# Banded attention: K and V shifted by 16 tokens, scores and PV on smaller parts of the array

**Trace summary.** How to read it: one execution, slowest core, us unless ns; L and a number is a source line. 1 busy time by engine, 2 the same in 40 slices (tenths; PEclk the granted TensorE clock), 3 DMA queues, 4 the chain that set the end, 5 groups by cost and what they waited for, 6 DMA issues and landing times.

```text
span 2198.2 us, 69793 instructions
## 1 busy us (share of the span) xinstructions
PE 2139.0 (97%) x27150; PEld 1971.1 (90%) x27150; DVE 1735.4 (79%) x2862; ACT 1419.9 (65%) x2194; POOL 371.4 (17%) x391
## 2 busy tenths in 40 slices
PE   7699999999999999999999999999999999999997
PEld 6589999999999999999899999999999999999997
DVE  8889999998888888889877677676776767767675
ACT  0166767677676766766676767667676676766764
POOL 0011111212121121111121211112111121211211
PEclk9899999999999999999999999999999999999998
DMA  9968867777777868775455455554555545555452
GB/s 391 302 150 200 190 161 164 156 170 160 167 157 165 169 153 170 157 168 136 112 130 135 124 135 132 124 136 122 137 130 125 139 121 136 128 128 139 122 133 81
DMA packets 766803, 338.22 MB, mean 154 GB/s; under 512 B 544512, under 2 KB 745888, under 8 KB 762656
## 3 DMA queue, kind: packets, MB, share of 16 engines
q1 hardware_dynamic: 766752, 337.50, 63.2%
HBM read 203.20 MB, written 67.11 MB: 123 GB/s over the span
## 4 chain that ended last, share of the span: by engine, by line
PE 94%; DMA 3%; DVE 1%; ACT 1%; issue 1%; POOL 0%; SPq 0%; POOLq 0%; DVEq 0%; ACTq 0%
PE ring L370 66%; PE ps_s L370 11%; PE ps_o L370 11%; PE ring L513 5%; DMA stat_x<-in_x 3%; PE ring L381 1%; ACT q_sb L613 0%; DVE stat_x L761 0%; ACT probT L640 0%; ACT xT L595 0%; DVE stat L787 0%; DVE x_turn L832 0%; POOL res L703 0%; DVE stat_x L763 0%; DVE nat_sum L764 0%
## 5 line engine op out<-in xcount | busy, mean ns | idle before, releaser
L370 PE MATMUL ring<-xT,w_hi 128*128 128x512 f32 x2048 | 652.3, 400 | 13.8 <-DVE w_lo L816 7.9
L370 PEld LDWEIGHTS ring<-xT,w_hi 128*128 128x128 f32 x2048 | 376.0, 189 | 100.3 <-DVE w_lo L816 8.0
L649 ACT ACTIVATE oT<-ps_o,b_in 128x512 fp32r<-128x512 f32 x256 | 162.2, 685 | 421.2 <-PE ps_o L370 421.2
L370 PE MATMUL ring<-xT,w_lo 128*128 128x512 f32 x1024 | 404.5, 395 | 0.0
L822 DVE SCALAR_TENSOR_TENSOR xT<-x_turn,neg_mean,xT 128x512 fp32r<-128x512 f32 x256 | 215.9, 884 | 231.9 <-ACT xT L595 231.9
L370 PE MATMUL ring<-wo_hi,oT 128*128 128x256 f32 x2048 | 391.3, 285 | 2.5 <-POOL oT L709 2.5
L703 POOL TENSOR_TENSOR res<-res,b_out 128x1024 f32<-128x1024 f32 x128 | 307.3, 2401 | 485.8 <-DMA res<-in_x 353.6
L370 PE MATMUL ring<-w_hi,xT 128*128 128x256 f32 x2048 | 384.3, 281 | 0.0
L613 ACT ACTIVATE q_sb<-ring,bq 64x512 f32<-64x512 f32 x512 | 349.8, 683 | 28.0 <-PE ring L370 15.4
L370 PEld LDWEIGHTS ring<-w_hi,xT 128*128 128x128 f32 x2048 | 323.5, 188 | 6.1
L370 PEld LDWEIGHTS ring<-wo_hi,oT 128*128 128x128 f32 x2048 | 322.0, 189 | 2.7 <-POOL oT L709 2.7
(11 more groups left out here) (73 smaller groups left out, 2782.0 us busy)
## 6 DMA issues: line engine op xcount, KB each, us to landing
xr<-in_x SPq DMA_DIRECT2D x512, 128.0 KB, 4.0
res<-in_x SPq DMA_DIRECT2D x128, 512.0 KB, 4.5
out<-res SPq DMA_DIRECT2D x128, 512.0 KB, 3.2
v_odd<-v_even SPq DMA_DIRECT2D x128, 384.0 KB, 3.5
stat_x<-in_x SPq DMA_DIRECT2D x32, 1024.0 KB, 7.7
nat_x<-in_x SPq DMA_DIRECT2D x64, 512.0 KB, 5.3
v_odd<-v_even SPq DMA_DIRECT2D x128, 96.0 KB, 3.1
v_odd<-v_even SPq DMA_DIRECT2D x128, 32.0 KB, 2.9
```

The source lines that it names most:

```text
L370: return pe.matmul(o, l, r, start=start, stop=stop)
L649: act.activation(oT[:, 0, k, 0:RING], ps_o[:, k], ACT.Identity, bias=b_in[:, 2 * KH + k:2 * KH + k + 1]).then_inc(ohi_made, 1)
```

**Old kernel.**

| what | before |
|---|---|
| time, median of 3 runs | 2200.75 us (2200.51 to 2202.52) |
| profiled execution: time, span | 2200.01 us, 2198.2 us |
| TensorE busy | 2139.0 us (97%), 27150 matmuls recorded |
| VectorE busy | 1735.4 us (79%) |
| ScalarE busy | 1419.9 us (65%) |
| GpSimd busy | 371.4 us (17%) |
| transfers | 338.22 MB, 766803 packets |

**Task.**

```python
def ref(x, w_in, b_in, w_out, b_out, band=16):      # x is the group-normed input
    B, T, F, C = x.shape; H = 4; D = C // H
    q, k, v = split(x.reshape(B*T, F, C) @ w_in.T + b_in, 3)      # then split into heads
    scores = einsum('bhid,bhjd->bhij', q, k) / sqrt(D)
    keep = abs(i - j) <= band
    attn = softmax(where(keep, scores, -inf))
    out = einsum('bhij,bhjd->bhid', attn, v)
    return out @ w_out.T + b_out
result = x + ref(_gn(x), ...)
```

**Patch.** K and V of a block now begin 16 tokens before its queries, so the blocks of queries lie at multiples of 32 and the halo of the output goes. A score matmul takes one head: 64 channels by 32 queries, on one of eight 64x32 parts of the array, in an order that goes through all eight; Q holds no zeros. A PV matmul takes one block of 64 keys by 64 channels, on one of four 64x64 parts, and streams 32 columns instead of 64. Channels 2p and 2p+1 of x lie on lane p, so that a lane has one mean and one deviation, and x is read in runs of 64 floats. V's bias goes through the output weights once, into the output's bias. Q's projection comes before K's.

```diff
 def block_order(ring):
-    odd = [((KB * a - BAND) % ring, (KB * a - QB) % ring) for a in range(wide)]
-    even = [(KB * a + BAND, KB * a) for a in range(wide)]
-    return odd + even
+    return [(q0, q0) for half in range(2) for q0 in range(QB * half, ring, KB)]
...
-    x_blocks = ....rearrange("(m n i) (k f j) -> f i m k n j", n=NB, i=QB, k=KH, j=QB)
+    x_blocks = ....rearrange("(m n i) (f j k) -> f i m n j k", n=NB, i=QB, k=KH, j=QB)
...
-        q_sb = sb("q_sb", [P, KH, NB, 2, QB])
+        q_sb = sb("q_sb", [P, KH, NB, QB])
-        probT = sb("probT", [P, 2, TT, HEADS, 2, QB])
+        probT = sb("probT", [P, 2, TT, HEADS, QB])
-        ps_o = psum("ps_o", [P, KH, RING])
+        ps_o = psum("ps_o", [P, 2, KH, RING // 2])
...
+        def quarter(h, s):
+            return h ^ s
...
+            def carry_bias():
+                pe.wait_ge(late_in, 16 * LATE)
+                for k in range(KH):
+                    last = mm(ps_o[:, 0].rearrange("p k t -> p (k t)")[:, 0:C],
+                              b_in[:, 2 * KH + k:2 * KH + k + 1].broadcast_to([P, P]), w_out[:, k],
+                              start=k == 0, stop=k == KH - 1)
+                last.then_inc(bias_carried, 1)
...
             def scores(pair):
-                for blk, (q0, k0) in enumerate(BLOCKS):
+                for blk in [HB * (n % 2) + n // 2 for n in range(NB)]:
+                    q0, k0 = BLOCKS[blk]
                     s, e = blk // HB, blk % HB
-                    place = (q0 + HALO) % RING // QB
-                    for two in range(KH):
-                        last = mm(ps_s[2 * QB * two:2 * QB * (two + 1), s, e],
-                                  q_sb[:, two, place].rearrange("p a b -> p (a b)"),
-                                  window(k_sb[:, two], k0, KB))
+                    for h in range(HEADS):
+                        lanes = slice(D * (h % 2), D * (h % 2 + 1))
+                        at = QB * quarter(h, s)
+                        last = mm(ps_s[at:at + QB, s, e], q_sb[lanes, h // 2, q0 // QB],
+                                  window(k_sb[lanes, h // 2], k0, KB))
...
             def weigh_v(pair):
-                for s, v in enumerate((v_odd, v_even)):
+                for s, v in enumerate((v_even, v_odd)):
                     for i in range(TT):
-                        for h in range(HEADS):
-                            o = ps_o[D * (h % 2):D * (h % 2 + 1), h // 2].rearrange(
-                                "p (i c s q) -> p i c s q", c=2, s=2, q=QB)
-                            last = mm(o[:, i, :, s],
-                                      v[:, half, i, D * h:D * (h + 1)],
-                                      probT[:, s, i, h])
+                        for h, c in [(2 * k + e ^ c, c) for k in range(KH) for e in range(2) for c in range(2)]:
+                            keys = slice(KB * c, KB * (c + 1))
+                            at = KB * i + QB * s
+                            last = mm(ps_o[D * (h % 2):D * (h % 2 + 1), c, h // 2, at:at + QB],
+                                      v[keys, half, i, D * h:D * (h + 1)], probT[keys, s, i, quarter(h, s)])
...
             def keep_q(pair):                              # ScalarE: four evictions become two
-                    for h in range(2):
-                        lanes = slice(D * h, D * (h + 1))
-                        act.activation(q_sb[lanes, m, :, h], ring_bank[2 + m][lanes]..., bias=bq[lanes, m:m + 1], ...)
+                    act.activation(q_sb[:, m], ring_bank[m][:]..., bias=bq[:, m:m + 1], ...)
...
             def keep_p(pair):                              # likewise
-                    for c in range(2):
-                        lanes = slice(KB * c, KB * (c + 1))
-                        act.activation(probT[lanes, s, :, :, c], ring_bank[2 + s][lanes]..., ACT.Identity)
+                    act.activation(probT[:, s], ring_bank[2 + s][:]..., ACT.Identity).then_inc(p_kept, 1)
...
-            def halo(pair):                                # GpSimd
-                pool.tensor_copy(oT[:, :, :, RING:RING + HALO], oT[:, :, :, 0:HALO])
...
             def turn_x(pair):                              # VectorE
-                dve.transpose(x_turn[:].rearrange("p k t -> p (k t)"),
-                              xr[:, pair.slot(2)].rearrange("p k n j -> p (k n j)"))
+                dve.transpose(x_turn[:].rearrange("p k (n i) -> p k n i", i=QB),
+                              xr[:, pair.slot(2)].rearrange("p n j k -> p k n j"))
...
             def o_low(pair):                               # VectorE; o_high on ScalarE likewise
-                for k in range(KH):
-                    dve.scalar_tensor_tensor(out=oT[:, 1, k, 0:RING], in0=ps_o[:, k], scalar=b_in[...],
-                                             in1=oT[:, 0, k, 0:RING].bitcast(F32), op0=ALU.add, op1=ALU.subtract)
+                for c in range(2):
+                    dve.tensor_tensor(key_half(oT[:, 1], c), ps_o[:, c].rearrange("p k (i q) -> p (k i) q", q=KB),
+                                      key_half(oT[:, 0], c).bitcast(F32), ALU.subtract)
```

More of the change, by code:

```diff
@@ L150, in banded_attention @@
         stat = sb("stat", [P, KH, 2])
-        neg_mean = [sb(f"neg_mean{b}", [P, KH]) for b in range(B)]
-        rstd = sb("rstd", [P, KH])
+        neg_mean = [sb(f"neg_mean{b}", [P, 1]) for b in range(B)]
+        rstd = sb("rstd", [P, 1])
+        variance = sb("variance", [P, 1])
+        newton = sb("newton", [P, 1])
         t1 = sb("t1", [P, KH])
@@ L195, in banded_attention @@
         bq_made = sem("bq_made")
+        bias_carried = sem("bias_carried")
+        bias_added = sem("bias_added")
         pe_idle = sem("pe_idle")
@@ L254, in main, with key_half @@
                 step(Pair(t), 1)
+        def quarter(h, s):
+            return h ^ s
+        def key_half(rows, c):
+            return rows.rearrange("p k (i c q) -> p c (k i) q", c=2, q=KB)[:, c]
         def at_step(t, n):
@@ L394, in average_groups @@
                 pe.wait_ge(fin_dve, 2)
-                mm(small[:, 0:2 * KH], average[:], stat[:].rearrange("p a b -> p (a b)")).then_inc(fin_pe, 1)
+                for k in range(KH):
+                    last = mm(small[:, 0:2], average[:], stat[:, k], start=k == 0, stop=k == KH - 1)
+                last.then_inc(fin_pe, 1)
                 pe.wait_ge(fin_dve, 5)
-                mm(small[:, 8:8 + KH], average[:], t2[:]).then_inc(fin_pe, 1)
+                for k in range(KH):
+                    last = mm(small[:, 8:9], average[:], t2[:, k:k + 1], start=k == 0, stop=k == KH - 1)
+                last.then_inc(fin_pe, 1)
+            def carry_bias():
+                pe.wait_ge(late_in, 16 * LATE)
+                for k in range(KH):
+                    last = mm(ps_o[:, 0].rearrange("p k t -> p (k t)")[:, 0:C],
+                              b_in[:, 2 * KH + k:2 * KH + k + 1].broadcast_to([P, P]), w_out[:, k],
+                              start=k == 0, stop=k == KH - 1)
+                last.then_inc(bias_carried, 1)
             def average_lanes(t):
@@ L424, in weights_split, with project_q @@
                     pe.wait_ge(fin_dve, DEVIATIONS[b] + n)
-            def project_k(pair, b):
+            def project_q(pair, b):
                 weights_split(pair, b, 1)
-                pe.wait_ge(xlo_made, pair.counts(KH))
+                pe.wait_ge(xlo_made, pair.counts())
                 for m in range(KH):
@@ L465, in project_v @@
                 for u in range(2):
-                    pe.wait_ge(k_kept, pair.over(1) * KH + u + 1)
+                    pe.wait_ge(q_kept, pair.over(1) * KH + u + 1)
                     for n in range(2):
                         t = 2 * u + n
-                        cols = slice(HALO + P * t, HALO + P * (t + 1))
+                        cols = slice(P * t, P * (t + 1))
                         for k in range(KH):
@@ L506, in turn_p @@
                     if exists(pair + 1):
-                        pe.wait_ge(q_kept, (pair + 1).over(1) * Q_OPS + Q_OPS // KH * (s + 1))
+                        pe.wait_ge(k_kept, (pair + 1).over(1) * KH + s + 1)
                     else:
@@ L519, in weigh_v @@
                 pe.wait_ge(v_moved[half], (pair.over(2) + 1) * 48)
+                if at_step(pair, 0):
+                    pe.wait_ge(bias_added, 1)
                 if later(pair - 1):
@@ L536, in project_out @@
                     pe.wait_ge(wo_split, KH)
-                pe.wait_ge(halo_made, pair.counts())
+                pe.wait_ge(olo_made, pair.counts(KH))
                 for u in range(2):
@@ L593, in x_high @@
                 act.wait_ge(x_turned, pair.counts())
-                for k in range(KH):
-                    act.activation(xT[:, pair.slot(2), 0, k, HALO:], x_turn[:, k], ACT.Identity,
-                                   bias=neg_mean[b][:, k:k + 1]).then_inc(xhi_made, 1)
+                act.activation(xT[:, pair.slot(2), 0, :, HALO:], x_turn[:], ACT.Identity,
```

(30 more changed lines are left out.)

112 lines of the change are left out of this document (50 added, 62 removed).

**Estimate beforehand.** TensorE was taken to bound the kernel, with only scores and PV counting: 256 matmuls at 12 ns, 3.07 us per pair against 3.89, 0.82 us less, 105 us over 128 pairs, giving 2096 us; range 1970 to 2330 us.

**Outcome.** Change in run time: -0.4%.

The changed kernel takes 2190.74 us (median of 6 runs, 2188.48 to 2196.54) against 2200.4 us before (6 runs): a ratio of 0.996, 95% interval 0.9945 to 0.9975. The forecast was 2096 us.

The account below looks back on a forecast made before the run.

Parts of the forecast that it names:

- the 0.82 us forecast: Scores and PV of one pair: 256 recorded matmuls at 12 ns, 3.07 us in place of 3.89; over 128 pairs 105 us.
- TensorE bounds the kernel, and only what is taken from it counts: Whole kernel: TensorE busy 97% of the span; work taken from ScalarE, GpSimd and transfers is off the path.
- The mean of 12 ns per recorded matmul: Scores and PV after the change: estimated 12 ns for each of 256 recorded matmuls per pair; at 15.2 ns nothing is gained.
- the two halves of the array already overlap, so smaller parts overlap further: Scores and PV: 30.4 ns per matmul, below 50 ns of streaming, read as overlap of halves used in turn.
- a step of 30 ns: Scores and PV before: 3.89 us per pair for 128 recorded matmuls, 30.4 ns apiece, against some 50 ns to stream 64 columns.
- 6.3 ns with full overlap: Scores (50/8) and PV (25/4) per small matmul: 1.6 us per pair, 293 us less in all, a floor of 1908 us.
- the doubled count: Scores and PV: 256 recorded matmuls per pair after the change against 128 before, each bringing a weight load.
- The strongest way to the other side: Scores and PV: weight loads or issue hold small matmuls to 20 ns, 1.2 us more per pair, 2357 us; slower 0.33.
- VectorE takes back a part of a large gain: First half: VectorE, busy eight or nine tenths, would take back part of a gain much larger than 105 us.

**Why the prediction was right in its direction and wrong in its size.**

**The gain was forecast at 105 us; it was 9.7 us (2200.4 to 2190.74).** Two things are the cause. In the later turns of the two loops, 106 of the 128 pairs, a pair became 0.41 us shorter, half of the 0.82 us forecast: the scores gained 0.31 us and PV next to nothing. And the 19 pairs whose instructions are met for the first time (straight code, and the first turns of the loops) became 28.9 us longer in all, because TensorE stopped in them 22 times, 30.4 us, before instructions that waited for nothing in the trace; most likely for its own code. The prediction had no term for this. The wide range from 1970 to 2330 us holds the measured time, but not for its reasons: the prediction named no way in which a gain and a loss would cancel, and gave an unchanged time a chance of 0.05.

**TensorE bounds the kernel, and only what is taken from it counts: nearly right.** Of the 0.41 us that a pair in the loops gained, 0.39 lie between its first score matmul and its first projection (3.89 to 3.50 us), so the 399 us of work that ScalarE lost brought next to nothing. With both the scores and PV put back to their old form, the rest of the change (shift, channels per lane, bias, no halo) took 2194.17 us, 6 us less than before (ratio 0.9973, 0.9962 to 0.9985): a pair in the loops takes 16.07 us in place of 16.12, with scores and PV as long as before. What in the rest brings this was not looked into, nor why pair 1 begins 2.9 us later (130.28 against 127.41 us); it does so with the rest alone too (130.08 us).

**The mean of 12 ns per recorded matmul: too low, and two numbers in one.** The forecast took 12 ns for each of the 256 small matmuls of a pair, where before there were 128 at 30.4 ns. Scores and PV take 3.50 us per pair for 256 matmuls, 13.7 ns. The scores take 1.50 us in the mean (11.7 ns each, as forecast) in place of 1.92. PV takes 2.0 us (15.6 ns each) in place of 1.97: twice the matmuls at half the time each. With the scores alone changed and PV as it was the kernel took 2164.13 us and a pair in the loop 15.76 us, so the scores carry most of the gain (0.31 us of the 0.36; 0.05 come with the rest). With PV alone changed it took 2221.65 us.

**The step that failed: the two halves of the array already overlap, so smaller parts overlap further.** From a step of 30 ns, shorter than the 50 ns in which 64 columns stream, the prediction took it that streaming sets the rate; from there came 6.3 ns with full overlap and, allowing for the loads, its 12 ns for scores and PV alike. For PV the columns that it loads decide. In the changed kernel, half of PV's streamed columns left PV at 1.99 us; half of the loaded columns, at the same places and with the same number of instructions, brought it to 1.28 us. In the kernel before, half of the streamed columns left PV at 1.94 us of 1.97. PV loads 64 columns of V per matmul in both forms, once over all 128 rows at 31 ns (1.97 us / 64), then over 64 rows at 15.6 ns: half the array's height, twice the number, the same time. So the step of 30 ns was no sign of an overlap that more parts would carry on; in PV it was the time of the loads, and PV's half of the sum was sized at 12 ns where it measured 15.6. The scores went from 64 loaded columns over 128 rows to 32 over 64 rows, and by the same reading that is why they gained; no run changed their load alone. What holds them at 11 to 12 ns is not settled: with half of their streamed columns the time from their first matmul to the last one's end went only from 1.49 to 1.29 us.

The Trainium skill (TensorEngine Tiling (Array Packing), Theoretical Speedup) lists a tiling factor for each small dimension and "Up to 2×" for one of at most 64. Both kinds of matmul went from 128 rows to 64. The scores' 1.92 to 1.50 us lies inside that bound, with the loaded columns halved as well; PV's 1.97 to 2.0 us shows that the bound promises nothing where twice as many matmuls load as many columns each.

**What the prediction left out: the code itself.** The prediction put the doubled count at a weight load each, and at nothing for bringing the instructions. The change raised TensorE's instructions per pair from about 420 to about 670, matmuls and loads. In the later turns of a loop TensorE never stopped. In straight code a pair took 18.55 us (166.95/9) at the start and 17.9 us at the batch boundary, with 22 stops of up to 1.9 us (30.4 us in all) before instructions that wait for nothing. With 8 more pairs taken out of the last loop, the changed kernel took 2212.63 us, and those pairs 17.7 us in place of 15.7; in the kernel before, with the same edit, those pairs took 16.12 us, as in its loop (2202.04 us, 2.6 us more than the 2199.48 us of the kernel before beside it, and lost elsewhere). With 544 instructions per pair (scores alone changed) straight pairs took 16.6 us against 15.76 in the loop, with 12.1 us of stops in the 19 pairs; in the kernel before, with about 420, there was none. So it follows the number of instructions that are met for the first time, not the work of those pairs. That TensorE waits for the fetch is inferred from this: the trace shows the idle time and the packets of the instruction queue (37 before, 59 after; 8 more straight pairs bring 14 packets before and 22 after), not the fetch that each stop waited for. The straight pairs were longest at the start, where transfers kept the DMA engines busy for 0.68 of the time, against 0.44 at the batch boundary and 0.43 in the 8 pairs taken out of the last loop; whether transfers slow the fetch was not tried.

The Trainium skill (Runtime: NRT & Kernel Launch, Instruction fetch mechanics) says that instructions come in blocks of 16 KiB and that crossing a block is "mostly hidden". The blocks agree: 0.97 MB in 59 packets is 16.4 KB each. Hidden they were with about 420 instructions per pair, not wholly with 544, and not with 670.

**The strongest way to the other side: named wrongly.** It was to be a small matmul held to 20 ns in every pair, for 2357 us, a time outside the prediction's own range. The measured mean is 13.7 ns. The loss came from elsewhere and only in 19 of the 128 pairs, but it took back two thirds of the 43.3 us that the loops gained.

**VectorE takes back a part of a large gain: did not come up.** TensorE has no recorded wait in the later turns of the loops.

**What to carry to other kernels.**

Before small matmuls are cut into more and smaller ones, count the columns that are loaded, not only those streamed: where the load sets the rate, twice as many loads over half the rows is the same time. Count the new instructions too, and look at which stretches are straight code, since a change that gains in the loops can lose there. When a change has several parts, try each alone: here the scores without PV give 2164 us, where both give 2191.

**What the runs showed of the hardware that had not been expected.**

- Code met for the first time: with some 670 TensorE instructions in a pair of 16 us, TensorE stopped 22 times in 19 pairs, for up to 1.9 us; in the kernel before, with some 420, it did not. From 17.7 us per straight pair and 22 packets more for 8 pairs (2.75 per pair), an estimate is 6.4 us for a packet of 16 KB. It is a mean and not the whole account: a pair with 544 instructions lies midway between 1.75 and 2.75 packets, so at that rate its code would take some 14 us, less than the pair, and yet TensorE stopped 13 times there.
- After a stop the clock may fall. In pair 1 a stop of 1.71 us is followed by this stretch of 5 us, with a granted clock of 0.73 (the third number from the end of a row), and the next is still at 0.93 (the 5 us ahead of it are at 1.00):

```profile
135.00:140.00 5.00, 4.54 (x48) 3.72 (x49) 4.93 (x6) 2.70 (x4) 0.00 (x1) 0.73 1.11 234
140.00:145.00 5.00, 5.00 (x28) 4.31 (x27) 4.93 (x18) 2.08 (x4) 0.16 (x1) 0.93 0.80 146
```

  In it matmuls of 512 columns came 0.43 us apart in place of 0.23, the lower of the two levels (1.2 GHz in place of 2.4). Over pairs 1 to 9 the granted clock was 0.96, and 1.00 before. Pairs 1 to 9 took 25.5 us more than nine pairs of the loop (166.95 against 9 times 15.72); the stops are 16.5 us of it (13.0 and 3.5), and the slower clock is a part of the rest.
- PV on 64x64 parts begins 0.09 us later behind scores on 128x64 parts than PV in its old form does (2.01 against 1.92 us after the first score matmul). Behind scores on 64x32 parts it begins after 1.58 and 1.42 us by turns, in the two pairs of a loop's turn; why the two differ was not tried.
